# W2 staged twice and split row by row, and the causal mask of query tiles 0 and 1 added by TensorE, in the first item

## The edit

Both parts concern item 0 alone. W2 is loaded a first time a little earlier, its first half squared by ScalarE ahead of attention step 0 and its second in steps 3 and 4; the scale is made in steps 5 and 6. It is then loaded a second time, half by half, into the part of `g_all` that the next item's Q and K do not use, and split row by row (16 rows of 128x512) in steps 22 to 29 and 37 to 44 by ScalarE, one step later each by VectorE. In query tiles 0 and 1 TensorE adds the mask, by a matmul of an identity with the mask into each head's diagonal block, and VectorE takes the maxima of a whole group by one reduction. (The declarations of the new semaphores and of `ident_b`, and its making by GpSimd, are left out here.)

```diff
...
 SPLIT_1 = {8: 2, 10: 3, 12: 0, 14: 1}
-W2_LOAD = {4: 1, 6: 0}
-SQUARE_2 = {10 + n: k for n, k in enumerate(QUARTERS)}
-STAT_2 = 14
-SPLIT_2 = {STAT_2 + 2 + n: k for n, k in enumerate(QUARTERS)}
+SQUARE_2 = {3: 0, 4: 1}
+STAT_2 = 5
+RELOAD_2 = {10: 1, 31: 0}
+W2_ROWS = [FJ // 2 * half + n for half in (1, 0) for n in range(FJ // 2)]
+HIGH_2 = {s: j for s, j in zip([*range(22, 30), *range(37, 45)], W2_ROWS)}
+LOW_2 = {s + 1: j for s, j in HIGH_2.items()}
 SQUARE_1 = {5: 2, 6: 3, 8: 0, 9: 1}
...
+        def w2_late(j):
+
+            s, q = divmod(j % (FJ // 2), FJ // 4)
+            return g_all[:, s, DK * q:DK * (q + 1), T // 2:].bitcast(F32)
+
+        def row_chunks(w):
+            return w.rearrange("p (k c) -> p k c", k=DK)
+
+        def masked_by_pe(i, heads):
+
+            return i == 0 and heads > 1
+
         def hidden_bank(j):
...
+            def w2_load(half):
+
+                sp.wait_ge(low_split, SPLITS + DK // 2 * (2 - half))
+                rows = slice(FJ // 2 * half, FJ // 2 * (half + 1))
+                sp.dma_start(w2_stage[:, rows], w2_rows[:, rows]).then_inc(w2_in[half], 16)
+
+            def w2_reload(half):
+
+                sp.wait_ge(squared, SPLITS + 2 * DK)
+                sp.wait_ge(low_split, SPLITS + DK + FJ // 2 * (1 - half))
+                for j in range(FJ // 2 * half, FJ // 2 * (half + 1)):
+                    sp.dma_start(w2_late(j), row_chunks(w2_rows[:, j])).then_inc(w2_again[half], 16)
+
             def rows_out(i, t):
...
                 guard_rows(i, 1)
+                if first:
+                    w2_load(1)
                 z_turn(i, 3)
...
                     load_x(i + 1, 1)
+                if first:
+                    w2_load(0)
                 for s in range(STEPS):
...
                         row_turn(i, ROW_AT[s - 1])
-                    if first and s in W2_LOAD:
-                        half = W2_LOAD[s]
-                        sp.wait_ge(biased, 2)
-                        sp.wait_ge(low_split, SPLITS + DK // 2 * (2 - half))
-                        rows = slice(FJ // 2 * half, FJ // 2 * (half + 1))
-                        sp.dma_start(w2_stage[:, rows], w2_rows[:, rows]).then_inc(w2_in[half], 16)
-
+                    if first and s in RELOAD_2:
+                        w2_reload(RELOAD_2[s])
             def iteration(i):
...
                         act.wait_ge(stacked, 16 * STACK_DMAS * (f + 2))
+                        if f == 0:
+                            act.wait_ge(low_split, SPLITS + DK + FJ)
                     act.activation(g_hi[:, j], probs[:, j % 2], ACT.Copy, scale=scale[:, 4:5]).then_inc(g_high, 1)
...
+            def square_2(k):
+                act.wait_ge(w2_in[k // 2], 16)
+                act.activation(w2_hi[:, 4 * k:4 * k + 4], w2_stage[:, 4 * k:4 * k + 4], ACT.Square,
+                               accum_out=sq_f[:, 1, k:k + 1]).then_inc(squared, 1)
+
             def split_high_1(k):
...
                     if s in UNIT_EVAC and i + 1 < B:
-                        if first:
-                            act.wait_ge(low_split, SPLITS + 2 * DK)
                         unit_high(i + 1, UNIT_EVAC[s])
...
                         if s in SQUARE_2:
-                            k = SQUARE_2[s]
-                            act.wait_ge(w2_in[k // 2], 16)
-                            act.activation(w2_hi[:, 4 * k:4 * k + 4], w2_stage[:, 4 * k:4 * k + 4], ACT.Square,
-                                           accum_out=sq_f[:, 1, k:k + 1]).then_inc(squared, 1)
-                        if s in SPLIT_2:
-                            k = SPLIT_2[s]
+                            square_2(SQUARE_2[s])
+                        if s in HIGH_2:
+                            j = HIGH_2[s]
                             act.wait_ge(scaled, 4)
-                            act.activation(w2_hi[:, 4 * k:4 * k + 4], w2_stage[:, 4 * k:4 * k + 4], ACT.Copy,
+                            act.wait_ge(w2_again[j // (FJ // 2)], 16 * FJ // 2)
+                            act.activation(row_chunks(w2_hi[:, j]), w2_late(j), ACT.Copy,
                                            scale=scale[:, 5:6]).then_inc(high_split, 1)
...
                 z_rows_high(0, t)
+            for k in QUARTERS[0:2]:
+                square_2(k)
             attention(0, True)
...
                                      stacks[0:GUARD_ROW, 0, j, dt, qt * P:(qt + 1) * P],
-                                     stacks[0:GUARD_ROW, 1, j, dt, 0:width], start=True, stop=True,
-                                     skip_group_check=True)
+                                     stacks[0:GUARD_ROW, 1, j, dt, 0:width], start=True,
+                                     stop=not masked_by_pe(i, heads), skip_group_check=True)
+                    if masked_by_pe(i, heads):
+                        last = pe.matmul(ps[:, a * width + qt * P:(a + 1) * width], ident_b[:], mask,
+                                         start=False, stop=True, skip_group_check=True)
                 last.then_inc(scored, 1)
...
                 width = (qt + 1) * P
+                if masked_by_pe(i, heads):
+                    dt, j = divmod(h0, HPT)
+                    ps = score_ps[u % 2][:, 0:heads * width].rearrange("p (a k) -> p a k", a=heads)
+                    dve.tensor_reduce(rmax[:, qt % 2, j:j + heads, dt], ps, AX_X, ALU.max).then_inc(maxed, 1)
+                    return
                 for a in range(heads):
...
                     dve.tensor_scalar(gates_f[:], gates[:], cf, None, ALU.mult).then_inc(scaled, 1)
-                if s in SPLIT_2:
-                    k = SPLIT_2[s]
-                    dve.wait_ge(high_split, SPLITS + DK + QUARTERS.index(k) + 1)
-                    rows = slice(4 * k, 4 * k + 4)
-                    dve.scalar_tensor_tensor(w2_lo[:, rows], w2_stage[:, rows], scale[:, 5:6], w2_hi[:, rows],
+                if s in LOW_2:
+                    j = LOW_2[s]
+                    dve.wait_ge(high_split, SPLITS + DK + W2_ROWS.index(j) + 1)
+                    dve.scalar_tensor_tensor(row_chunks(w2_lo[:, j]), w2_late(j), scale[:, 5:6], row_chunks(w2_hi[:, j]),
                                              ALU.mult, ALU.subtract).then_inc(low_split, 1)
...
```

More of the change, by code:

```diff
@@ L39 @@
 LOWEST = -3e38
-COLS, BIASES, LATE, CONSTS = 2, 3, 6, 12
+COLS, BIASES, LATE, CONSTS = 2, 3, 6, 14
 GROUPS = [(qt, h0, max(1, TT // (qt + 1) if qt < 2 else 1))
@@ L245, in build @@
         ident_h = sb("ident_h", [P, P], F16)
+        ident_b = sb("ident_b", [P, P], BF16)
         ident = sb("ident", [P, P])
@@ L285, in build @@
         w2_in = [sem("w2_in0"), sem("w2_in1")]
+        w2_again = [sem("w2_again0"), sem("w2_again1")]
         biases_in, late_in = sem("biases_in"), sem("late_in")
@@ L485, in _ @@
             pool.memset(ident_h[:], 0.0).then_inc(consts_made, 1)
+            pool.memset(ident_b[:], 0.0).then_inc(consts_made, 1)
             pool.memset(log_p, LOG_P).then_inc(consts_made, 1)
@@ L488, in _ @@
             pool.memset(v_all[:, :, :, DH + 1:DH + 2], 0.0).then_inc(consts_made, 1)
-            pool.wait_ge(consts_made, 9)
+            pool.wait_ge(consts_made, 10)
             pool.affine_select(out=ident_h[:], in_=ident_h[:], compare_op=ALU.not_equal, fill=1.0, base=0,
@@ L492, in _ @@
             pool.affine_select(out=ident[:], in_=ident[:], compare_op=ALU.not_equal, fill=1.0, base=0,
+                               pattern=[[-1, P]], channel_multiplier=1).then_inc(consts_made, 1)
+            pool.affine_select(out=ident_b[:], in_=ident_b[:], compare_op=ALU.not_equal, fill=1.0, base=0,
                                pattern=[[-1, P]], channel_multiplier=1).then_inc(consts_made, 1)
```

## The computation

```python
h = layernorm(x, gamma1, beta1)
Q, K, V = (h @ Wq + bq), (h @ Wk + bk), (h @ Wv + bv)      # 16 heads of 32
scores = einsum('bhqd,bhkd->bhqk', Q, K) / sqrt(32)
scores = where(causal, scores, -inf)
ctx = einsum('bhqk,bhkd->bhqd', softmax(scores), V)
x1 = x + ctx @ Wo + bo
h2 = layernorm(x1, gamma2, beta2)
ff = gelu(h2 @ W1 + b1, exact) @ W2 + b2
out = x + gate * (x1 + ff - x)
```

## The kernel as it stood

| | before |
|---|---|
| median of three runs (lowest to highest) | 2581.97 us (2578.55 to 2582.35) |
| profiled execution: its time, its span | 2581.41 us, 2579.7 us |
| busy share of the span: TensorE, VectorE, ScalarE, GpSimd | 97%, 73%, 61%, 25% |
| 50 to 100 us: TensorE, VectorE, ScalarE busy; granted clock | 33.64, 45.31, 23.51 us; 0.72 |
| 100 to 150 us: the same | 29.32, 41.95, 40.27 us; 0.57 |
| 150 to 200 us: the same | 39.08, 38.34, 35.25 us; 0.89 |
| 200 to 250 us: the same | 50.00, 35.38, 23.12 us; 1.00 |

### One profiled run, no edit

One profiled execution on the slowest core, in us unless ns is written; L12 is line 12 of the kernel. 1 busy time (PEld: TensorE's weight loads), 2 busy tenths in 40 slices (PEclk: granted clock), 3 DMA queues, 4 the chain that ended last, 5 costly groups with the idle time before them and its releaser, 6 DMA issues.

```text
span 2579.7 us, 49972 instructions
## 1 busy us (share of the span) xinstructions
PE 2505.6 (97%) x18390; PEld 1331.3 (52%) x18390; DVE 1876.3 (73%) x4914; ACT 1565.8 (61%) x2580; POOL 656.5 (25%) x1308
## 2 busy tenths in 40 slices
PE   7669999999999999999999999999999999999999
PEld 3334555545455554555555455554555545455565
DVE  7877868677676776868577776767767687786872
ACT  5574756657475664757567475665746566475661
POOL 2241322313122131322213132231322213132230
PEclk9579999999999999999999999999999999999999
DMA  6413141321313123131311313122132321314110
GB/s 203 112 20 76 39 95 30 79 50 47 87 38 87 38 55 74 35 90 42 83 34 47 87 38 87 38 71 58 46 80 46 78 42 46 79 38 95 25 43 17
DMA packets 310916, 159.52 MB, mean 62 GB/s; under 512 B 188304, under 2 KB 280464, under 8 KB 310160
## 3 DMA queue, kind: packets, MB, share of 16 engines
q1 hardware_dynamic: 308544, 155.28, 25.8%
q10 hardware_dynamic: 2128, 1.06, 0.2%
HBM read 46.69 MB, written 16.78 MB: 25 GB/s over the span
## 4 chain that ended last, share of the span: by engine, by line
PE 91%; DVE 4%; ACT 2%; issue 1%; DMA 1%; POOL 1%; ACTq 0%; DVEq 0%; POOLq 0%
PE dense L961 24%; PE dense L943 23%; PE score L882 18%; PE score L1013 5%; PE trans L832 5%; PE dense L981 5%; PE value L1032 3%; PE trans L981 2%; PE value L1034 2%; PE trans L943 2%; DVE pt_lo L1169 1%; DVE score L1306 1%; PE score L901 1%; PE trans L901 1%; PE trans L813 1%
## 5 line engine op out<-in xcount | busy, mean ns | idle before, releaser
L701 ACT ACTIVATE probs<-trans,small 128x512 f32<-128x512 f32 (+1 forms) x704 | 518.6, 739 | 299.5 <-PE trans L832 286.5
L961 PE MATMUL dense<-w_hi,g_all 128*128 128x512 f16 x2048 | 638.5, 379 | 0.0
L1169 DVE TENSOR_TENSOR pt_lo<-probs,pt_hi 128x512 f16<-128x512 f32 (+1 forms) x704 | 467.6, 665 | 206.2 <-PE value L1034 154.7
L534 POOL TENSOR_SCALAR_AFFINE_SELECT probs<-probs 128x128 f32<-128x128 f32 (+2 forms) x704 | 299.4, 426 | 1010.7 <-ACT probs L701 1008.9
L943 PE MATMUL dense<-h_all,w_hi 128*128 128x512 f16 x1800 | 535.6, 379 | 0.0
L1306 DVE CUSTOM_DVE_ANT_0 score<-score,mask_wide 128x512 f32<-128x512 f32 (+3 forms) x1024 | 483.0, 508 | 60.2 <-PE score L1013 59.3
L625 ACT ACTIVATE pt_hi<-probs 128x512 f16<-128x512 f32 (+1 forms) x704 | 409.3, 581 | 43.0 <-POOL probs L534 43.0
L961 PE MATMUL dense<-w_lo,g_all 128*128 128x512 f16 x1024 | 387.6, 379 | 0.0
L943 PE MATMUL dense<-h_all,w_lo 128*128 128x512 f16 x900 | 340.8, 379 | 0.0
L685 ACT ACTIVATE probs<-dense,b,small 128x512 f32<-128x512 f32 x225 | 174.9, 777 | 258.9 <-PE dense L943 258.8
L882 PE MATMUL score<-z_all,w_hi 128*128 128x512 f16 x960 | 286.3, 380 | 2.1 <-DVE rmax L1306 1.8
(11 more groups left out here) (189 smaller groups left out, 3495.5 us busy)
## 6 DMA issues: line engine op xcount, KB each, us to landing
stacks<-g_all SPq DMA_DIRECT2D x360, 128.0 KB, 2.4
xn<-in_x SPq DMA_DIRECT2D x64, 256.0 KB, 2.9
out<-att SPq DMA_DIRECT2D x64, 256.0 KB, 2.2
base<-in_x SPq DMA_DIRECT2D x60, 256.0 KB, 2.8
g_all<-in_L_cond_W SPq DMA_DIRECT2D x4, 2048.0 KB, 13.1
stacks<-w_hi SPq DMA_DIRECT2D x24, 128.0 KB, 2.3
stacks<-max_rows SPq DMA_DIRECT2D x128, 4.0 KB, 1.8
h_all<-row_parts SPq DMA_TRANSPOSE x96, 3.1
```

What stands on the lines that cost most here:

```text
L534: pool.affine_select(out=own, in_=own, compare_op=ALU.is_ge, fill=0.0, base=0, pattern=[[0, heads], [1, P]], channel_multiplier=-1).then_i ...
L701: act.activation(probs[:, g % 3, 0:width], trans_ps[g % 2][:, 0:width], ACT.Exp, bias=log_p, scale=exp_scale).then_inc(exp_done, 1)
L961: mm = pe.matmul(ff_bank(t)[:], gsrc[:, j, t * P:(t + 1) * P], wsrc[:, j], start=(n == 0), stop=(n == F_MMS - 1))
L1169: dve.tensor_tensor(pt_lo[:, g % 2, 0:width], probs[:, g % 3, 0:width], pt_hi[:, g % 3, 0:width], ALU.subtract).then_inc(p_low, 1)
```

## On the chip

New time over old: 1.0023, so close to no change.

| | before | after |
|---|---|---|
| median (lowest to highest), 10 runs each | 2581.64 us (2578.55 to 2584.11) | 2587.35 us (2585.49 to 2589.78) |
| ratio, 95% interval | | 1.0023 (1.0015 to 1.0031) |
| profiled execution: its time, its span | 2581.41, 2579.7 us | 2588.42, 2586.7 us |

The changed kernel is slower by 5.7 us, 0.2%. The first fence has the groups of the changed kernel, 60 to 205 us, that answer to the earlier trace rows: sixteen row splits on each engine in place of four, the squares, and one reduction for each of the four groups of query tile 0.

A forecast was written before the change was run, and what follows sets the result against it. VectorE and ScalarE were taken to bound the kernel up to 200 us, TensorE from there. Terms -11 + 6 + 5 + 1 - 1.5 gave about 0: 2582 us, range 2573 to 2590.

The forecast's parts named there:

- splits taken out: Steps 16 to 19: four W2 splits of 2.36 us leave VectorE, with a 2.5 us ScalarE wait; about 11 us won.
- squares in front: Ahead of step 0: first exponential 10 us late, 4 of them work that leaves later steps; about 6 us lost.
- row splits: Steps 22 to 45: 16 of some 0.6 us on each engine, ScalarE absorbing perhaps half; 5 us lost.
- second reload: Some six steps for W2's second reload to land in; 1 us put on the wait for it.
- masks: Item 0's masks: single reductions save VectorE some 3 us, 32 more matmuls return half; 1.5 us won.

## Afterwards

### Why the prediction was right, and which of its terms failed

The main cause of the 5.7 us is the second half of W2: its second reload in step 31 and its eight row splits in steps 37 to 45. With both left out the kernel took 2578.16 us, 9.2 us less than the changed kernel and 3.2 us less than the one before; with the reload alone left out it took 2583.15 us, with the splits alone left out 2584.84 us.

The prediction's sum was -11 (splits taken out) + 6 (squares in front) + 5 (row splits) + 1 (second reload) - 1.5 (masks), about 0, with a range of 2573 to 2590 us. The time lies in that range, near its slow end.

- **The splits taken out of steps 16 to 19: right.** 11 us were forecast. Between the exponentials of steps 16 and 21 the kernel before took 20.6 us (132.75 to 153.34) and the changed one 8.7 us (138.66 to 147.33): 11.9 us won.
- **The first load and the squares ahead of step 0: the size was met by luck.** The first exponential was to start 10 us late, and 4 of these were to come back because the later steps lose the squares: 6 lost. It started 4.3 us late. The changed execution ran 1.2 us earlier from the start, and above all the load was sized too large: the forecast took 13.1 us, the median of four large loads, two of which ran in the first 50 us beside the other weights, while the first W2 load was issued at 93.96 us and its square began at 102.99: 9.0 us. And the 4 us did not come back: steps 0 to 16 took 31.9 us in place of 30.3. Steps 3 to 5, with the other two squares and a wait of 1.2 us for their load, took 7.7 us in place of 2.7, and steps 10 to 16, freed of 7.7 us of squares, became only 2.4 us shorter, with a wait of ScalarE for TensorE of 3.1 us among them. So step 16 was 5.9 us late. With the load, the squares and the scale put back where they had stood, step 16 came 6.5 us earlier, but steps 16 to 21 then took 12.2 us and not 8.7, and 2.6 us came back in the time. The two terms are not independent, as the sum takes them to be.
- **The row splits: right, a little small.** 5 us were forecast, at 0.6 us each. They measured 0.75 us on VectorE and 0.72 us on ScalarE. From step 37 to step 43 the kernel before takes 9.7 us, and the kernel with late splits but no second reload 12.8 us: 3.1 us for those eight. From step 21 to step 36, where the first eight lie, the changed kernel takes 31.1 us against 27.5 before, 3.5 us more; that part was not tried alone.
- **The second reload: the step that failed.** The prediction gave it 1 us, for ScalarE's wait until it has landed. ScalarE never waited for it. What waited was the row turn behind it in SyncE's program, a transposing transfer whose landing ScalarE and TensorE need: SyncE issued the eight transfers for 6.2 us, so the turn went out 2.0 us after its rows were ready, and beside the reload's traffic it took 5.4 us to land in place of 3.1. ScalarE then stood 3.4 us and TensorE 4.1 us, and step 36 took 5.3 us in place of 1.7. Leaving the reload out brought back 4.2 us, and 6.7 us where the late splits were gone too. Putting it behind the turn removed those waits and brought a 5.8 us wait for the reload itself, 2589.89 us: there it took 10.4 us from its first issue (179.32 us) to the split that waited for it (189.72), and there is no room for that in either order, since steps 31 to 36 took 9.4 us in the kernel before. The Trainium skill, page "DMA: Bandwidth & Descriptors", section "Issuing engines are not separate DMA queues", calls the time a sequencer takes to initiate a transfer usually small beside the transfer. For one transfer the trace agrees, with 0.63 us of issue (the median of the eight) against 4.4 us to landing; but eight in a row held SyncE for 6.21 us, and the turn stood behind them.
- **TensorE's clock at the end of item 0: missing from the prediction.** With the added waits and splits TensorE is busy 2.1 us of 5 from 195 to 200 us, where the kernel before has 3.4, and the granted clock falls to 0.50 (1.2 GHz, the lower of its two levels) from 200 to 205 us and 0.53 from 205 to 210, where the kernel before has 1.00. The twelve matmuls of 512 columns after 204.08 us take 5.1 us to the transposes of the context rows at 209.16; before, twelve such took 2.6 us (197.66 to 200.25): 2.5 us lost at the point where TensorE becomes the bound. The Trainium skill, page "TensorE: Matmul & The Clock Gate", section "Wait — 56ns, not 53.3ns?", gives 427 ns from start to start for 512 columns with the array cold and 216 ns warm; the trace agrees, with 5.08 us over twelve (423 ns) and 2.59 us over twelve (216 ns). The clock could not be held fixed, so how much of the 5.7 us is its doing is read from this trace and not shown by a run.
- **The masks: 1.5 us forecast, next to nothing measured.** Alone they gave a ratio of 0.9993 (0.9984 to 1.0002), and the first W1 split came 0.2 us earlier. VectorE's reductions are shorter (2.6 us for the four of query tile 0), but it waits 2.3 us for the added matmuls, 32 in all. The 1.2 us by which the changed kernel reaches its W1 splits earlier was already there when the scores began (67.47 us against 68.77), so it is none of theirs.
- **The sum.** By the steps' starts in the two traces: 4.3 us late at step 0 and 5.9 at step 16, 6.0 early at step 21, 2.5 early at step 36, 1.1 late at step 37, 5.3 late at step 43, and 8.9 late at the transposes that end item 0. Item 1 loses another 0.9 us, items 8 to 15 give back 2.9, and the profiled spans differ by 7.0; the medians differ by 5.7. The change leaves the program of items 8 to 15 alone; from 1270 to 2370 us TensorE waited 2.2 us for three row turns in the profiled execution of the kernel before and for none in that of the changed one. The kernel with the masks alone lacks those waits too and is 2.0 us lower in the median while it ends item 0 only 0.1 us earlier. Why they come and go was not tried.

The forecast put the balance at about 0 because a landing time was priced for the reload but not what stands behind it in the issuing engine's order. That the time still fell into the range owes something to luck: by the prediction's own premise, that a time lost before 200 us is one of the whole execution, 8.9 us on its 2582 us make 2590.9 us, at the edge of the range, and what came back in items 8 to 15 had no part in it.

### What to carry to other kernels

Moving work out of a crowded stretch wins what the trace promises there, but count it again at the place where it lands: eight splits of 0.7 us cost 3 us in steps where ScalarE had no time left. When a transfer is added, price three things: its landing, the time its issue holds the queue's engine, and whatever small transfer comes next on that engine, for here leaving out a reload that nobody waited for brought back 4.2 us, because a turn of 3 us stood behind it. And look at the clock where an idle TensorE takes over as the bound, since its first matmuls can run at half speed, as twelve of them did here (423 ns each and not 216).

### What the runs showed of the hardware that was not expected

- Issuing eight transfers of 256 KB, whose destination lies in pieces of 512 bytes, held SyncE for 6.21 us (0.60 to 1.03 us each), while one 2 MB load of the same matrix in pieces of 2 KB held it for 0.38 us: the cost of issue does not follow the size. What sets it was not tried; a 2 MB load of W1 in the first 20 us held SyncE for 5.7 us.
- A transposing transfer that lands in 3.1 us alone took 5.4 us beside some 2 MB of reload, and 5.6 us where another one stood behind the reload.
